# Six-layer local-attention stack on eight cores: the softmax's exponentials by groups of 64 keys with bias and accumulated sums, and a new order of steps

**Trace summary.** The page is one execution under the profiler, slowest core; times in us unless marked ns, Lnnn a source line. Parts: engine busy times, 40 slices in busy tenths (PEclk is TensorE's granted clock), DMA queues, the critical chain, the costliest instruction groups (busy, mean ns, idle before and its releaser), DMA issues. The chain is left out here.

```text
span 778.6 us, 20220 instructions; the slowest of 8 cores (773.3 to 778.6 us)
## 1 busy us (share of the span) xinstructions
PE 627.8 (81%) x7800; PEld 399.6 (51%) x7800; DVE 604.0 (78%) x1302; ACT 442.7 (57%) x853; POOL 430.5 (55%) x515
## 2 busy tenths in 40 slices
PE   9207679899989998999899899977466878795994
PEld 6106246465656565655556465645233445563563
DVE  4997578989989989898889899965778666653445
ACT  2020367768767868787777768763255645572220
POOL 2000888788877887988688788831354151500000
PEclk8757679999999999999999999997569989898898
DMA  4810000000600141043105100010050000000000
GB/s 109 216 42 0 0 26 26 26 26 26 166 26 26 49 141 50 2 110 92 38 24 146 47 27 26 27 45 5 16 165 1 2 1 1 2 2 1 1 0 15
DMA packets 34401, 34.01 MB, mean 44 GB/s; under 512 B 6657, under 2 KB 26882, under 8 KB 34306
## 3 DMA queue, kind: packets, MB, share of 16 engines
q1 hardware_dynamic: 33584, 32.37, 15.2%
q10 hardware_dynamic: 722, 0.35, 0.3%
HBM read 21.44 MB, written 0.26 MB: 28 GB/s over the span
## 5 line engine op out<-in xcount | busy, mean ns | idle before, releaser
L818 POOL TENSOR_TENSOR stack_rn<-stack_ss,all_neg_half 128x8 f32<-128x8 f32 x96 | 161.4, 1685 | 24.0 <-DVE stack_ss L1060 23.9
L824 POOL TENSOR_TENSOR stack_t<-stack_qc,stack_sinq 128x256 f32<-128x256 f32 x192 | 138.3, 742 | 39.0 <-ACT stack_qc L862 31.8
L928 PE MATMUL stack_q_ps<-early_wqk,stack_XT 128*128 128x512 f32 x192 | 103.2, 632 | 5.8 <-DVE stack_qk L1079 5.8
L875 ACT COPY early_QK<-stack_tr_ps 128x512 f32<-128x512 f32 x96 | 56.9, 593 | 31.0 <-PE stack_tr_ps L940 30.7
L1060 DVE TENSOR_REDUCE stack_ss<-stack_sq 128x8 f32<-128x512 f32 x96 | 65.1, 678 | 7.5 <-ACT stack_sq L858 7.4
L858 ACT ACTIVATE stack_sq<-stack_q_ps 128x512 f32<-128x512 f32 x96 | 57.0, 609 | 21.7 <-PE stack_q_ps L928 21.7
L940 PEld LDWEIGHTS stack_tr_ps<-all_first_ident,stack_qk 128*128 128x128 f32 x384 | 45.6, 144 | 44.4 <-DVE stack_qk L1079 22.2
L940 PE MATMUL stack_tr_ps<-all_first_ident,stack_qk 128*128 128x128 f32 x384 | 62.0, 285 | 7.4 <-ACT early_QK L875 3.7
L888 ACT COPY early_PT<-stack_s_ps 64x512 f32<-64x512 f32 x96 | 55.9, 582 | 10.6 <-PE stack_s_ps L964 8.0
L829 POOL TENSOR_TENSOR stack_t<-stack_t 128x512 f32<-128x512 f32 x48 | 61.0, 1270 | 0.0
L862 ACT COPY stack_qc<-stack_q_ps 128x512 f32<-128x512 f32 x96 | 57.0, 594 | 6.2 <-PE stack_q_ps L928 4.5
(11 more groups left out here) (327 smaller groups left out, 1514.8 us busy)
## 6 DMA issues: line engine op xcount, KB each, us to landing
stack_V<-stack_V SPq DMA_DIRECT2D x24, 384.0 KB, 3.5
early_wqk<-in_wqkv SPq DMA_DIRECT2D x12, 512.0 KB, 6.6
early_wv<-in_wqkv SPq DMA_DIRECT2D x6, 512.0 KB, 9.3
early_wo<-in_wo SPq DMA_DIRECT2D x6, 512.0 KB, 11.1
early_w<-in_w SPq DMA_DIRECT2D x6, 341.0 KB, 9.6
stack_V<-stack_V SPq DMA_DIRECT2D x24, 64.0 KB, 3.2
early_w<-in_w SPq DMA_DIRECT2D x6, 192.0 KB, 7.9
late_moe_w_g<-in_moe_w_g SPq DMA_DIRECT2D x1, 1024.0 KB, 10.6
```

The source lines that it names most:

```text
L818: pool.tensor_tensor(rn[:, n, :], ss[:, n, :], neg_half[:, 0:8], ALU.pow).then_inc(rn_made.sem, 1)
L824: last = pool.tensor_tensor(o, x, s, ALU.mult)
L875: copy(QK[:, :, 2 * g:2 * g + 2, W + t * P:W + (t + 1) * P], tr_ps[:].rearrange("p (z c) x -> p z c x", z=2)) \
L928: mm(bank(i, step, n)[:], hT(n % 2), wqk[:, p, n // 2].rearrange("p c n -> p (c n)"), start=True, stop=True) \
```

**Old kernel.**

| what | before |
|---|---|
| time, median of 3 runs | 787.3 us (781.48, 787.3, 826.82) |
| profiled execution, its own time | 780.54 us |
| its span, slowest core (core 2) | 778.6 us (cores: 773.3 to 778.6) |
| PE (TensorE) busy | 627.8 us, 81% of the span |
| DVE (VectorE) busy | 604.0 us, 78% |
| ACT (ScalarE) busy | 442.7 us, 57% |
| POOL (GpSimd) busy | 430.5 us, 55% |

**Reference program.**

```python
for i in range(DEPTH):                                   # DEPTH = 6, HEADS = 16, DIM_HEAD = 64, WINDOW = 32
    x = attn_layer(shift_tokens(x), Wqkv[i], q_scale[i], k_scale[i], Wo[i]) + x
    x = ffn_layer(shift_tokens(x), ln_g[i], ln_b[i], W1[i], b1[i], W2[i], b2[i]) + x
...
# local_attention: each window of 32 queries sees its own 32 keys and the 32 before them
sim = jnp.einsum('bhwie,bhwje->bhwij', bq, bk2) * QK_SCALE
sim = jnp.where(mask, -jnp.finfo(sim.dtype).max, sim)
attn = jax.nn.softmax(sim, -1)                           # over 64 keys
out = jnp.einsum('bhwij,bhwje->bhwie', attn, bv2)
```

**Modification.** VectorE now takes the negated maxima of the groups and no longer subtracts them, and it no longer sums the exponentials. ScalarE does eight exponentials of 128 by 64 in place of one of 128 by 512; each takes its group's negated maximum as a per-partition bias and writes the group's sum through `accum_out`. The step `shift` is renamed `top`, and all times of the table `AT` are new, `PERIOD` among them.

```diff
-        PERIOD = 34.473
+        PERIOD = 34.250
         AT = {
...
-            "scores": (25.295, 40.651),
-            "shift": (27.968, 32.585, 42.153, 43.483),
-            "exp": (32.755, 34.029, 43.597, 45.027),
-            "sum": (34.745, 36.3, 44.813, 46.368),
-            "pT": (36.633, 38.023, 46.536, 48.156),
-            "pTkeep": (37.469, 38.719, 47.437, 48.792),
...
+            "scores": (21.366, 37.37),
+            "top": (23.47, 24.71, 39.166, 40.356),
+            "exp": (24.242, 25.992, 39.89, 41.19),
+            "sum": (25.915, 27.465, 41.561, 43.113),
+            "pT": (27.904, 28.784, 42.684, 44.236),
+            "pTkeep": (31.182, 33.882, 44.43, 45.68),
...
                 elif step == "exp":
-                    act.wait_ge(*p_shifted(i, n + 1))
-                    nc.scalar.activation(s_ps[n % 2][:], s_ps[n % 2][:], ACT.Exp).then_inc(p_exp.sem, 1)
+                    act.wait_ge(*top_made(i, n + 1))
+                    act.wait_ge(*sum_step(i - 1, n + 1))
+                    for g in range(8):
+                        group = s_ps[n % 2][:, g * 2 * W:(g + 1) * 2 * W]
+                        last = nc.scalar.activation(group, group, ACT.Exp, bias=top[:, n, g:g + 1], accum_out=den[:, n, g:g + 1])
+                    last.then_inc(p_exp.sem, 1)
...
-                elif step == "shift":
+                elif step == "top":
                     dve.wait_ge(*s_made(i, n // HALVES + 1))
-                    red(top[:, n, :], keys(s_ps[n % 2][:]), op=ALU.max, axis=X_AXIS).then_inc(top_made.sem, 1)
-                    dve.wait_ge(*top_made(i, n + 1))
-                    tt(keys(s_ps[n % 2][:]), keys(s_ps[n % 2][:]), bc(top[:, n, :], 2, 2 * W), ALU.subtract).then_inc(p_shifted.sem, 1)
+                    dve.wait_ge(*p_exp(i - 1, n + 1))
+                    red(top[:, n, :], keys(s_ps[n % 2][:]), op=ALU.max, axis=X_AXIS, negate=True).then_inc(top_made.sem, 1)
                 elif step == "sum":
                     dve.wait_ge(*p_exp(i, n + 1))
-                    red(den[:, n, :], keys(s_ps[n % 2][:]), op=ALU.add, axis=X_AXIS).then_inc(sum_step.sem, 1)
-                    dve.wait_ge(*sum_step(i, 2 * n + 1))
                     nc.vector.reciprocal(inv[:, n, :], den[:, n, :]).then_inc(sum_step.sem, 1)
-                    dve.wait_ge(*sum_step(i, 2 * n + 2))
+                    dve.wait_ge(*sum_step(i, n + 1))
                     dve.wait_ge(*pT_made(i - 1, n + 1))
                     tt(keys(pr[:, n, :]), keys(s_ps[n % 2][:]), bc(inv[:, n, :], 2, 2 * W), ALU.mult).then_inc(p_scaled.sem, 1)
```

More of the change, by code:

```diff
@@ L689, in layer_stack @@
         (proj_made, sq_made, qc_made, ss_made, rn_made, t1_made, t2_made, added, pool_added, scaled, flip_made, qkT_kept,
-         v_made, v_kept, v_moved0, v_moved1, s_made, p_shifted, p_exp, p_scaled, pT_made, pT_kept,
+         v_made, v_kept, v_moved0, v_moved1, s_made, p_exp, p_scaled, pT_made, pT_kept,
          o_made, oT_kept, y_made, x_added, xf_made, var_made, rstd_made, xn_made, xnT_made, xnT_kept,
@@ L694, in layer_stack @@
             t2_made=CHUNKS, added=CHUNKS - len(POOL_ADDS), pool_added=len(POOL_ADDS), scaled=CHUNKS, flip_made=CHUNKS, qkT_kept=CHUNKS,
-            v_made=4, v_kept=4, v_moved0=16 * 2, v_moved1=16 * 2, s_made=OCTS, p_shifted=SPLITS, p_exp=SPLITS,
+            v_made=4, v_kept=4, v_moved0=16 * 2, v_moved1=16 * 2, s_made=OCTS, p_exp=SPLITS,
             p_scaled=SPLITS, pT_made=SPLITS, pT_kept=SPLITS, o_made=PARTS, oT_kept=PARTS, y_made=1, x_added=1,
             xf_made=1, var_made=1, rstd_made=1, xn_made=HALVES, xnT_made=1, xnT_kept=1, up_made=NF, gelu_made=NF,
-            hh_made=NF, fy_made=1, x_done=1, top_made=SPLITS, sum_step=2 * SPLITS, f_step=2 * HALVES)
+            hh_made=NF, fy_made=1, x_done=1, top_made=SPLITS, sum_step=SPLITS, f_step=2 * HALVES)
@@ new lines, in layer_stack @@
+            "proj": (0, 0.86, 7.37, 10.426, 11.286, 14.746, 20.186, 25.103),
+            "square": (1.832, 3.316, 8.73, 13.64, 16.07, 16.56, 21.242, 29.442),
+            "copy": (1.362, 2.846, 9.71, 13.17, 15.6, 17.05, 21.732, 28.972),
+            "ss": (2.489, 8.271, 9.823, 14.347, 16.727, 19.383, 22.878, 31.722),
+            "root": (3.41, 9.027, 12.017, 15.218, 19.448, 23.737, 27.967, 32.478),
+            "cos": (3.081, 6.706, 10.415, 14.939, 17.319, 18.778, 25.31, 30.297),
+            "sin": (2.03, 5.02, 10.637, 13.838, 18.068, 21.058, 26.587, 29.64),
@@ new lines, in layer_stack @@
+            "add": (3.805, 7.475, 12.147, 16.828, 20.305, 25.347, 28.425, 31.16),
+            "scale": (5.516, 11.02, 13.757, 18.188, 21.188, 26.875, 29.707, 34.218),
+            "flip": (6.93, 12.146, 15.606, 19.746, 23.116, 28.344, 31.4, 35.97),
+            "keep": (8.24, 14.13, 17.52, 20.382, 23.752, 30.312, 33.392, 36.606),
+            "v": (23.556, 30.54, 33.39, 36.41),
+            "vkeep": (32.432, 32.912, 35.132, 38.056),
+            "scores": (21.366, 37.37),
+            "top": (23.47, 24.71, 39.166, 40.356),
@@ new lines, in layer_stack @@
+            "exp": (24.242, 25.992, 39.89, 41.19),
+            "sum": (25.915, 27.465, 41.561, 43.113),
+            "pT": (27.904, 28.784, 42.684, 44.236),
+            "pTkeep": (31.182, 33.882, 44.43, 45.68),
+            "move": (33.555, 38.699),
+            "pv": (39.12, 40.1, 46.936, 47.916),
+            "okeep": (43.47, 46.93, 48.87, 49.36),
+            "out": (50.396,),
+            "xadd": (54.225,),
+            "xflip": (55.296,),
+            "stats": (56.028,),
+            "rstd": (57.307,),
@@ L742, in layer_stack @@
+            "xn": (58.32,),
+            "xnflip": (59.133,),
+            "xnT": (59.792,),
+            "up": (60.434, 61.294, 63.93),
+            "gelu": (62.842, 64.182, 65.052),
+            "hh": (63.372, 65.152, 65.582),
+            "down": (66.19,),
+            "xdone": (67.756,),
+            "tables": (-1.936,)}
         AT["weights"] = (max(AT["move"]) + 0.1,)
```

**Effect.** Change in run time: +6.6%.

| what | before | after |
|---|---|---|
| time, median of 4 runs each, side by side | 793.44 us (781.48 to 826.82) | 835.38 us (833.3 to 836.95) |
| ratio after to before | | 1.0657, 95% interval 1.0557 to 1.0756 |
| profiled execution, span of the slowest core | 778.6 us | 834.0 us |
| spans of the cores | 773.3 to 778.6 us | 815.0 to 834.0 us |
| granted clock of the cores, mean | 0.902 to 0.914 | 0.861 to 0.911 |

The kernel became 6.6% slower, about 52 us. (The medians include executions in a disturbed state of the chip, which the ratio leaves out; so the ratio is larger than that of the medians.)

What follows compares the result with a forecast made beforehand. TensorE and VectorE were taken to bound the 35.9 us turn together, with ScalarE becoming fullest after the change. A turn about 0.8 us longer, 12 times, adds 10 us: 797 us, with 771 to 826 holding it 8 times in 10.

Steps and rivals of the forecast that it cites:

- VectorE's relief: Steady stack turn: dropping subtraction (0.70 us) and sum (0.68), four times a turn, takes 5.5 us off VectorE, to 27 us.
- the best turn: Steady stack: TensorE's 33.6 us a turn stay, so the turn falls at best from 35.9 to about 34.5 us.
- ScalarE's work: Softmax exponentials: eight pieces, 2.5 us, replace one of 0.59; 7.7 us more a turn, 27.0 to 34.7, read-out unpriced.
- The step that failed: Steady stack: ScalarE, fullest at 34.7 us in strict order with partly unfilled waits for TensorE, lengthens the turn about 0.8 us.
- The rival: ScalarE's sum read-outs: 100 ns a group, 3.2 us a turn, turn 2 us longer, 812 us; slower by over 2%: 0.42.

**Why the prediction was wrong.**

The forecast was 797 us, 10 us more than before, with a range of 771 to 826, and no change beyond 2% as likely as a loss beyond it; the kernel took 835.38 us, 6.6% over the one before.

**Main cause, shown.** The eight small exponentials of a split, each with a read-out of its sum, hold ScalarE for 2.33 us, where one exponential of 0.59 stood before. With the exponential made whole again and all else of the change kept, the kernel took 786.62 us, 0.991 of the time before. With that whole exponential and 1.65 us of idle work on ScalarE behind it that nobody waits for, 2.33 us a split again, it took 827.69 us, 1.056. Its cores at the full clock took 812.1 to 818.9 us in the profiled execution, as those of the whole change (815.0 and 816.9), against 773.3 to 778.6 in the kernel before. So ScalarE's time alone, and not what waits for the sums, brings nearly all of the loss. With only the read-outs left out, and VectorE summing again, eleven turns at the full clock took 415.2 us, against 438.9 in the whole change and 401.1 before: the read-outs are more than half of what is lost at the full clock.

**VectorE's relief: somewhat smaller, and worth little.** The prediction took 5.5 us a turn off VectorE, by the durations of the subtraction and the sum, and set 34.5 us as the best turn, for TensorE's sake. Over the whole span of core 7 VectorE's busy time fell from 602.6 to 545.2 us, 4.8 a turn: its instructions of 512 columns last 0.68 to 0.70 us, but neighbours start about 0.6 apart. With ScalarE's pieces taken away, TensorE was busy 325 of 350 us as before (327), and the kernel gained 0.9%, about 7 us or 0.6 us a turn: less than half of the 1.4 us by which the best turn (34.5) is shorter than that of before (35.9).

**ScalarE's work: right in sum.** The prediction priced one of the eight exponentials, a piece, at 0.315 us from copies of 128 and 256 columns and a gelu with a bias, without the read-out. It was 0.29 us with the read-out: 0.21 for the exponential and 0.08 for the read-out, since neighbours overlap. Two errors nearly cancelled, and ScalarE's busy time a turn was foreseen as 34.7 us and measured as 34.3.

**The step that failed: from 34.7 us busy to the length of the turn.** The prediction set 34.7 beside a turn of 35.9 and let the turn grow by 0.8 us, for waits for TensorE "that the new order can't fill wholly". The turn grew by 3.4 us at the full clock (eleven turns took 401.1 us before, 438.9 after). ScalarE's own account for 350 us shows where: 300.3 us busy and 41.6 us idle for TensorE's transposes, 4.8 us a turn. This wait is there whether ScalarE is full or not: with one exponential per split it was 5.7 us a turn, with four pieces 4.7, with eight pieces without read-outs 4.5. It should have been added to the busy time: 34.3 plus 4.8 is 39.1 of the 40.0 us that a turn took in that stretch. The other kernels keep the same account: four pieces 30.5 plus 4.7 in turns of 36.2, eight without read-outs 32.0 plus 4.5 in turns of 37.7. What keeps the wait at this length stays open. In the kernel before, ScalarE waited 26.5 us in that stretch for the same transposes and 21.4 for V's product; how much of such waits would remain was not to be read from the trace before, but the engine idled 8.9 us a turn there (86.4 us of 350), and that was in sight.

**The rival was priced too low.** The prediction's slow case, 812 us, came from 0.1 us for a read-out on top of 0.315 for a piece, 37.9 busy us a turn and a turn 2 us longer. The read-out costs 0.08 us and the piece without it 0.21, so ScalarE was busy 34.3 us only, and the turn still grew by 3.4: the same step, from busy time to turn, was too cheap here too.

**A part that the prediction left out: the clock.** In the profiled execution six of eight cores ran the first turns of the stack at about 0.8, which the kernel before did not. Core 5 took 834.0 us and core 7 815.0 for the same program. The forecast read a granted clock of 0.99 and had no term for a lower one. At the full clock the change costs 38.3 us (core 7, 776.7 to 815.0), and the rest of the some 52 us is put down to the clock, as only cores with a lower one show it; no run takes the two apart.

**The order of steps had no term of its own.** It matters. The new order with the operations of before took 855.48 us, the new operations in the order of before 867.51, both together 835.38. `exp` to `exp` is as little as 1.3 us in the new table, where a split takes 2.33. With four pieces, 1.39 us a split, the kernel took 788.08 us, 1.011 of the one before, and its turns at the full clock were no longer than before (36.2 us, with 36.5 before): so the loss sets in above 1.39 us a split. Two readings fit that. A split may outgrow what its order gives it, or ScalarE's busy time and its standing wait may fill the turn, as the sums above have it. The runs don't part them, as none has a table laid out for 2.33 us.

**What to carry to other kernels.**

Moving work from a full engine to one with a quarter of its time free pays only if that free time is not made of waits in a strict order: add the engine's remaining waits to its new busy time before comparing with the turn. Splitting one instruction into eight multiplies its fixed part, and an accumulated sum is an instruction of its own on ScalarE. When a table of steps is solved for new operations, measure the new step in isolation first: here the table gave 1.3 us to a step of 2.33.

**What the runs showed of the hardware.**

The accumulated sum appears as ACTIVATION_READ_ACCUMULATOR of 247 ns on average, of which the engine loses only 0.08 us, as it runs beside the next exponential. Exponentials of 64 columns with a bias take 328 to 341 ns each on average but follow one another every 0.21 us without the read-out and 0.29 with it; 128 columns with the read-out, 0.35. The Trainium skill, page "ScalarE: Activation LUTs", section "What ACT_TABLE_LOAD costs", puts the overlap of neighbours at 93 ns, by estimate a start every 0.24 us; without the read-out the trace has 0.21, and the measurement decides.

The granted clock differed between cores that ran the same program. Busy times and clock of the kernel after, core 5 from 150 to 200 and 300 to 350 us, and core 7 from 150 to 200 us:

```profile
core 5: us, PE busy (x) PEld busy (x) DVE busy (x) ACT busy (x) POOL busy (x), PEclk, DMA share, GB/s
...
150.00:200.00 50.00, 45.80 (x570) 29.59 (x570) 33.60 (x69) 42.14 (x132) 34.32 (x33) 0.81 0.07 20
...
300.00:350.00 50.00, 43.70 (x642) 27.70 (x640) 34.40 (x69) 41.59 (x124) 39.44 (x38) 0.98 0.18 52
```

```profile
core 7: us, PE busy (x) PEld busy (x) DVE busy (x) ACT busy (x) POOL busy (x), PEclk, DMA share, GB/s
...
150.00:200.00 50.00, 43.42 (x582) 27.12 (x580) 35.51 (x72) 45.16 (x136) 36.67 (x35) 1.00 0.10 29
```

From 140 to 280 us the share was about 0.8 on six cores and 1.00 on cores 6 and 7, and at 280 us it rose on all six at once. It was no mix of the levels of 1.2 and 2.4 GHz: equal matmuls from 160 to 240 us took about the same each, and longer than at 1.00, the level of 2.4 GHz (core 5, then core 7; minimum, median, maximum in ns):

```profile
L932 PE MATMUL stack_q_ps<-early_wqk,stack_XT x32: 698/701/814, 159.4 to 232.0; 128*128 128x512 f32 x32
...
L932 PE MATMUL stack_q_ps<-early_wqk,stack_XT x32: 592/592/697, 166.5 to 237.4; 128*128 128x512 f32 x32
```

A turn took 42.4 to 43.7 us there on the six cores, against 39.0 to 40.9 on core 7. Before the clocks parted, at about 120 us, TensorE did much the same on both cores: 9.33 us busy of the ten from 110 to 120 us on core 5, 9.08 on core 7. All four executions of the change have four to six such cores, always in pairs (0 and 1, 2 and 3, 4 and 5, 6 and 7), and these took 11 to 14 us more than the others on average. Executions of the kernel before show such cores too, at a mean clock of 0.87 and 791 to 794 us beside others at 0.90 and 775 to 785, but not all of them do. What decides which cores stay low stays open, and so does whether the change itself brings it on.
